# The last MLP of a block and the layer norm behind it, in another order

**Profiler page.** How to read it: one execution, slowest core, us unless ns; L and a number is a source line. 1 busy time by engine, 2 the same in 40 slices (tenths; PEclk the granted TensorE clock), 3 DMA queues, 4 the chain that set the end, 5 groups by cost and what they waited for, 6 DMA issues and landing times. The chain is left out here.

```text
span 715.2 us, 15926 instructions; the slowest of 8 cores (708.2 to 715.2 us)
## 1 busy us (share of the span) xinstructions
PE 656.9 (92%) x5873; PEld 454.2 (64%) x5873; DVE 495.1 (69%) x1122; ACT 479.1 (67%) x1282; POOL 207.4 (29%) x149
## 2 busy tenths in 40 slices
PE   3998999999889989998998898999999998998896
PEld 1446888877554468887764885656555555676574
DVE  3896788865549958887673899987868501573763
ACT  1977988885358889998833277556666786474662
POOL 0896355321609713442110223000000000531510
PEclk9999999999999999999999999999999999999999
DMA  5702333334010033333100330000000000130310
GB/s 120 222 0 61 90 92 90 90 107 137 0 30 0 0 90 91 90 90 90 32 1 0 90 86 1 1 1 1 1 1 1 1 1 0 34 105 16 91 31 11
DMA packets 27308, 35.72 MB, mean 50 GB/s; under 512 B 8456, under 2 KB 15840, under 8 KB 26592
## 3 DMA queue, kind: packets, MB, share of 16 engines
q1 hardware_dynamic: 27232, 34.71, 17.6%
HBM read 14.58 MB, written 0.20 MB: 21 GB/s over the span
## 5 line engine op out<-in xcount | busy, mean ns | idle before, releaser
L1877 DVE TENSOR_REDUCE c_mparts<-c_ps 128x1 f32<-128x512 f32 (+2 forms) x192 | 114.9, 650 | 22.7 <-PE c_ps L2096 14.7
L1998 ACT ACTIVATE c_ks<-c_ps 128x768 f32<-128x768 f32 (+2 forms) x128 | 94.2, 773 | 47.8 <-PE c_ps L2118 38.7
L1073 ACT ACTIVATE sS<-ps,mx 128x128 f32<-128x128 f32 x304 | 106.9, 379 | 18.9 <-DVE mx L723 18.8
L547 POOL TENSOR_TENSOR ta<-qk,rc 128x1024 f32<-128x1024 f32 x32 | 75.6, 2362 | 115.2 <-DVE tb L378 94.0
L723 DVE TENSOR_REDUCE mx<-ps 128x4 f32<-128x512 f32 x76 | 49.0, 685 | 46.6 <-PE ps L1275 46.6
L1200 PE MATMUL ps<-wqkv,sS 128*128 128x512 f32 x152 | 73.7, 612 | 5.0 <-DMA qks<-in_k_scale 3.3
L2096 PE MATMUL c_ps<-c_kT,c_qmT 128*128 128x512 f32 (+2 forms) x192 | 76.1, 428 | 1.9 <-ACT c_kT L1938 0.7
L2118 PE MATMUL c_ps<-c_qT,c_kT 128*128 128x384 f32 (+2 forms) x256 | 69.0, 358 | 3.9 <-ACT c_ks L1998 1.9
L1073 ACT ACTIVATION_READ_ACCUMULATOR sS<-ps,mx 128x1 f32 x304 | 66.5, 219 | 0.0
L2118 PEld LDWEIGHTS c_ps<-c_qT,c_kT 128*128 128x128 f32 x256 | 45.1, 190 | 20.6 <-ACT c_ks L1998 16.6
L1200 PEld LDWEIGHTS ps<-wqkv,sS 128*128 128x128 f32 x152 | 27.4, 194 | 42.8 <-issue 38.1
(11 more groups left out here) (201 smaller groups left out, 1517.3 us busy)
## 6 DMA issues: line engine op xcount, KB each, us to landing
vs<-v SPq DMA_DIRECT2D x38, 256.0 KB, 2.4
ve<-v SPq DMA_DIRECT2D x76, 128.0 KB, 2.4
wqkv<-in_wqkv SPq DMA_DIRECT2D x4, 768.0 KB, 5.7
rc<-in_rope_cc SPq DMA_DIRECT2D x2, 1024.0 KB, 10.2
rs<-in_rope_s SPq DMA_DIRECT2D x2, 1024.0 KB, 13.1
w<-in_w SPq DMA_DIRECT2D x4, 341.0 KB
x_tok<-in_x SPq DMA_DIRECT2D x4, 256.0 KB, 7.3
ta<-in_local_mask SPq DMA_DIRECT2D x1, 1024.0 KB, 7.1
```

What stands on the lines that cost most here:

```text
L547: nc.gpsimd.tensor_tensor(by_head(ta[:, i % 2]), by_head(qk[:, i]), rc[:, i].rearrange("p z a d -> p z (a d)").rearrange("p z (o d) -> p z ...
L1073: nc.scalar.activation(prob[:, slot(i), s, :], ps[:, score_bank(i, z), j * P:(j + 1) * P], ACT.Exp, bias=mx[:, p, s:s + 1], accum_out=rsum ...
L1877: nc.vector.tensor_reduce(mparts[:, n % 2, HG * j + h, part:part + 1], ps[:, MAX_BANK[unit], 0:width], AX_X, ALU.max).then_inc(S["c_max"], 1)
L1998: nc.scalar.activation(pr[:, step % 4, 2 * pair:2 * pair + 2, off:], ps[:, room:room + 2, off:QW], ACT.Exp, scale=float(D2) ** -0.5).then_ ...
```

**Starting point.**

| what | before |
|---|---|
| median of 3 executions | 734.97 us (723.54 to 739.58) |
| the profiled execution's own time | 716.95 us |
| its span, slowest core (core 2) | 715.2 us |
| spans of the 8 cores | 708.2 to 715.2 us |
| granted TensorE clock, core 2 (cores 1 and 7) | 0.990 (1.000) |
| busy, TensorE matmul | 656.9 us (92%) |
| busy, VectorE | 495.1 us (69%) |
| busy, ScalarE | 479.1 us (67%) |
| busy, GpSimd | 207.4 us (29%) |

**Computes.**

```python
def _layernorm(x, axis=-1, eps=1e-05):
    m = jnp.mean(x, axis=axis, keepdims=True)
    v = jnp.var(x, axis=axis, keepdims=True)
    return (x - m) / jnp.sqrt(v + eps)
...
        # end of each of the DEPTH = 2 layers, DIM = 128, HID = 341
        h = shift_token(x)
        mu = h.mean(-1, keepdims=True)
        var = h.var(-1, keepdims=True)
        h = (h - mu) / jnp.sqrt(var + 1e-05) * lg + lb
        h = h @ w1 + b1
        a, g = jnp.split(h, 2, axis=-1)
        h = a * jax.nn.gelu(g, approximate=False)
        x = x + h @ w2 + b2
...
    x = x + 0.5 * _L0_ffn_ref(_layernorm(x, axis=-1), ...)
    x = x + _L0_attn_ref(_layernorm(x, axis=-1), ...)
    x = x + 0.5 * _L0_ffn_ref(_layernorm(x, axis=-1), ...)
```

**Modification.** ScalarE copies group 3's turned tiles before gelu 8, not between gelu 8 and gelu 9. VectorE's list of gates and additions is reordered. The statistics of groups 0, 1 and 2 are aggregated inside block 1 (`ln_group`), GpSimd raises their variances to the power -0.5 there and normalizes the tiles of groups 0 and 1. Block 2 keeps the aggregation of group 3 and normalizes groups 3 and 2 on VectorE.

```diff
--- before.py
+++ after.py
@@ -83,9 +83,20 @@
 
 
 GO = (3, 0, 1, 2)
-LN_TILES = (range(4), range(4, NT), [4 * g + j for g in GO for j in range(4)], range(OWN0, NT))
+LN_TILES = (range(4), range(4, NT), range(NT - 4, NT), range(OWN0, NT))
 LN_DONE = (4, NT, 2 * NT, 2 * NT + OWN)
 LN_POOL = range(8, NT)
+LN_VECTOR = 16
+
+
+def ln_group(dve, nc, K, S, g):
+
+    dve.wait_ge(S["ln_stat"], NT + 4 * (g + 1))
+    for i in range(4 * g, 4 * g + 4):
+        nc.vector.bn_aggr(K.mv[:, i, :], K.st6[:, i, :]).then_inc(S["ln_aggr"], 1)
+    dve.wait_ge(S["ln_aggr"], NT + 4 * (g + 1))
+    four = slice(4 * g, 4 * g + 4)
+    nc.vector.tensor_scalar(K.vare[:, four], K.mv[:, four, 1], LN_EPS, None, ALU.add).then_inc(S["ln_var_early"], 1)
 
 
 def ln_vector(dve, nc, K, S, n):
@@ -475,7 +486,7 @@
         @block.gpsimd
         def _(pool):
             if which == 1:
-                pool.wait_ge(S["ln_y"], 2 * NT - len(LN_POOL) + OWN)
+                pool.wait_ge(S["ln_y"], LN_VECTOR + OWN)
             nc.gpsimd.memset(v[:, 0], 0.0).then_inc(S["v_zero"], 1)
             if which == 0:
                 nc.gpsimd.memset(floor[:, 0:1], -LEAST_SQUARES).then_inc(S["floor_set"], 1)
@@ -612,6 +623,17 @@
                     pool.wait_ge(S["rstd_part"], NGR * l + 3)
                     powers(3)
                     pool.wait_ge(S["rstd_part"], NGR * (l + 1))
+                    if l + 1 == DEPTH:
+                        for g in range(3):
+                            four = slice(4 * g, 4 * g + 4)
+                            pool.wait_ge(S["ln_var_early"], g + 1)
+                            nc.gpsimd.tensor_tensor(K.rstd[:, four], K.vare[:, four], sdh[:, 0, four],
+                                                    ALU.pow).then_inc(S["ln_rstd_early"], 1)
+                            if g < 2:
+                                pool.wait_ge(S["ln_rstd_early"], g + 1)
+                                for i in range(4 * g, 4 * g + 4):
+                                    nc.gpsimd.tensor_scalar(K.y[:, i, :], K.x[:, i, :], K.mv[:, i, 0:1], K.rstd_at(i),
+                                                            ALU.subtract, ALU.mult).then_inc(S["ln_y_pool"], 1)
 
         @block.vector
         def _(dve):
@@ -931,6 +953,8 @@
                         if which == 0:
                             dve.wait_ge(S["x_ffn"], G * (g + 1))
                             ln_stats(nc, K, S, range(G * g, G * (g + 1)))
+                            if g < 2:
+                                ln_group(dve, nc, K, S, g)
 
                 def zero_first():
 
@@ -961,14 +985,18 @@
                     aggregate(1, 3 * G, N)
                     norm_group(2)
                     gate(4)
+                    gate(5)
                     add_mlp(0)
-                    gate(5)
-                    for g in range(2, NGR):
-                        if g + 1 < NGR:
-                            norm_group(g + 1)
-                        for c in range(NC_):
-                            gate(NC_ * g + c)
-                        add_mlp(g - 1)
+                    norm_group(3)
+                    for u in range(6, 9):
+                        gate(u)
+                    add_mlp(1)
+                    gate(9)
+                    add_mlp(2)
+                    gate(10)
+                    gate(11)
+                    if l + 1 == DEPTH:
+                        ln_group(dve, nc, K, S, 2)
                 else:
                     add_attn(N - 1)
                     half_stats(N - 1)
@@ -1148,10 +1176,12 @@
                     out_ot(act, nc.scalar.copy, L, N - 1)
                     for u in range(2, 6):
                         gelu(u)
-                    for g in range(2, NGR):
-                        out_ht(g)
-                        for c in range(NC_):
-                            gelu(NC_ * g + c)
+                    out_ht(2)
+                    gelu(6)
+                    gelu(7)
+                    out_ht(3)
+                    for u in range(8, 12):
+                        gelu(u)
                 else:
                     out_ot(act, nc.scalar.copy, L, N - 1)
                     K.bring_table(nc, ACT.Sqrt)
@@ -1175,7 +1205,7 @@
 
                     if L % DEPTH == 0:
                         if which == 1:
-                            pe.wait_ge(S["ln_y"], 2 * NT - len(LN_POOL) + G * (g + 1))
+                            pe.wait_ge(S["ln_y"], LN_VECTOR + G * (g + 1))
                         elif G * g < LN_POOL[0]:
                             pe.wait_ge(S["ln_y"], G * (g + 1))
                         else:
@@ -1752,7 +1782,7 @@
 
         @block.gpsimd
         def _(pool):
-            pool.wait_ge(S["ln_y"], 2 * NT - len(LN_POOL))
+            pool.wait_ge(S["ln_y"], LN_VECTOR)
             nc.gpsimd.memset(qs[:, :, :, MROW:MROW + 2], 0.0).then_inc(S["c_zero"], 1)
             nc.gpsimd.memset(qs[:, :, :, MROW + 2:MROW + 3], 1.0).then_inc(S["c_zero"], 1)
             nc.gpsimd.memset(qs[:, :, :, MROW + 3:], 0.0).then_inc(S["c_zero"], 1)
@@ -1781,6 +1811,8 @@
         def _(dve):
             ln_vector(dve, nc, K, S, 2)
             ln_apply(dve, nc.vector, K, S, 2)
+            dve.wait_ge(S["ln_rstd_early"], 3)
+            ln_apply(dve, nc.vector, K, S, 2, range(8, 12))
             dve.wait_ge(S["c_batt"], 16)
 
             def biased(k):
@@ -2024,7 +2056,10 @@
                 kind, k, which = TURNS[t]
                 past(pe, S["c_turned"], t - 1)
                 if kind == "y":
-                    pe.wait_ge(S["ln_y"], NT - len(LN_POOL) + 4 * (k + 1))
+                    if GO[k] < 2:
+                        pe.wait_ge(S["ln_y_pool"], len(LN_POOL) + 4 * (GO[k] + 1))
+                    else:
+                        pe.wait_ge(S["ln_y"], NT - len(LN_POOL) + (4 if k == 0 else 8))
                 else:
 
                     pe.wait_ge(S["c_ks"], 2 * (k + 1))
@@ -2241,7 +2276,7 @@
 tp ht qkv v_mm squares v_out sumsq qk_out norms norm_max floor_set inv_norm own_sum own_turned half_set var_part rstd_part
 unit above q_mm cos_part sin_part o_norm to rot tq tk qt kt scores neg_max exps ptr pt pv row_sum ot wo_mm y_attn
 hid_ones h_first h_first_tp hT_first h_stat h_aggr h_var h_sd h_rstd h_norm h_tp hT w1_mm gelu gate w2_mm y_mlp
-x_first x_in ident_in x_attn x_ffn stored ln_stat ln_aggr ln_var ln_sd ln_rstd ln_y ln_y_pool
+x_first x_in ident_in x_attn x_ffn stored ln_stat ln_aggr ln_var ln_sd ln_rstd ln_y ln_y_pool ln_var_early ln_rstd_early
 c_w c_in c_batt c_on c_zero c_ones c_bias c_tp c_turned c_qkv c_biased c_cos c_sin c_rot c_hi c_qs c_ks c_lo c_v
 c_mx c_max c_mfin c_neg c_neghi c_mrow c_mlo c_q_tp c_q
 c_st c_exp c_pv c_acc c_acc_tp c_rsum c_o c_ot_tp c_ot c_proj c_xb"""
```

**Outcome.** The edit saved 1.3% of the run time.

| | before | after |
|---|---|---|
| median of 6 timed executions each | 730.38 us (723.54 to 739.58) | 715.24 us (712.45 to 739.52) |
| ratio after to before | | 0.9872, interval 0.9849 to 0.9896 |
| the profiled execution's own time | 716.95 us | 714.22 us |
| its span, slowest core | 715.2 us (core 2) | 712.4 us (core 1) |
| spans of the 8 cores | 708.2 to 715.2 us | 703.3 to 712.4 us |

The ratio leaves out executions in which one die ran disturbed, which is why it is nearer 1 than the two medians are; those of before that are left took 724 us. 1.3% of that is 9.3 us, with 7.5 to 10.9 us for the interval.

The account below looks back on a forecast made before the run. TensorE's chain was taken to bound block 1's last MLP. Terms 3.75 + 1.2 - 0.7 + 1.1 = 5.35 us, nearer 4 on cores whose clock never fell, were taken as 5 of 735; forecast 729 us, range 714 to 737.

Parts of the forecast that it names:

- TensorE waits 2.24 us for the copy; with the copy first this goes.: Block 9's product in block 1's last MLP: copying group 3 before gelu 8 removes the wait, counted as 2.2 us.
- This acts in the last MLP of block 1.: The predicted place of the change: block 1's last MLP, where two waits of TensorE, 2.24 and 1.20 us, are acted on.
- Gate 5 ahead of the additions gives most of 1.20 us; additions and aggregation between gates, about 0.7 us each, take 0.7 back.: VectorE's list in that MLP: 1.2 us gained at gate 5, 0.7 us lost to work between gates 5, 8 and 10.
- The third group's additions move forward, but this is masked by the fillers.: Before gate 10: additions fill 3.88 us on VectorE, but block 2 still waits for 38 filler transposes taking 4.31 us.
- The shorter layer norm in block 2 gives 1.1 us.: Block 2's start: aggregating 4 tiles instead of 16 saves 0.9 us, the second group's normalization 0.2 us more.
- The clock falls at the wait and costs 1.55 us.: Around block 9's product: granted clock 0.60, about 1.55 us lost; with the copy first the clock should hold.
- GpSimd's tiles could slow VectorE.: Strongest opposite case: slower VectorE and additions before gates 6, 9 and 10 hold up the MLP; 2 us slower, 737 us.

**Why the prediction was right in direction and range, and too small.**

The main cause of the measured 1.3% is that TensorE no longer waits 2.24 us, in each of the first network's two layers, for the last group's copy, which ScalarE had queued behind gelu 8. With that copy's move alone the kernel took 0.9939 of the time of before, 4.4 us less, and the stretch of each layer's MLP, measured between fixed instructions in the traces, shrank by 2.15 us. The new order of gates and additions on VectorE gives 1.6 us more, in the second layer only, read from the traces. The layer norm by groups gives next to nothing.

The forecast was 5 us less, 729 us in a range of 714 to 737; it was 9.3 us less, and the median was 715.24 us. That the median lies 14 us under the forecast and still, by 1.2 us, in the range says little of the change: of the six executions of before three took 735 to 740 us, of the six after it only one did. Point by point:

- **"TensorE waits 2.24 us for the copy; with the copy first this goes."** Right, 2.15 us measured.
- **"This acts in the last MLP of block 1."** This is the step that failed. The sum counted the wait once. The lists of ScalarE and VectorE stand in a loop over both layers, and the first layer's MLP, some 190 us earlier, had the same wait of 2.24 us. It gave another 2.15 us, or 3.8 where a clock had fallen. When the new order was kept out of the first layer, that wait came back on all 8 cores.
- **"Gate 5 ahead of the additions gives most of 1.20 us; additions and aggregation between gates, about 0.7 us each, take 0.7 back."** The wait of 1.20 us went, and VectorE's order is worth 1.6 us. The 0.7 came out near by luck: a group's additions took 2.7 us on VectorE (with the residual sum and the statistics) and its aggregation 0.5. The additions between gates cost nothing, as TensorE waited for no gate in the kernel that moved them alone. The aggregations cost 0.81 us, 0.33 and 0.27 of it in two waits of TensorE for gates: counted from the last variance sum of the second layer's MLP norm, block 2 starts after 27.78 us without them and after 28.59 with them.
- **"The third group's additions move forward, but this is masked by the fillers."** Right: after the change VectorE waits 1.57 us at the start of block 2, until the 38 fillers have run for 4.31 us.
- **"The shorter layer norm in block 2 gives 1.1 us."** 0.98 us measured: the first projection comes 3.66 us after block 2's start and not 4.64. Less the 0.81 us that the moved aggregations cost, 0.17 us is left. Alone, in the old order, the layer norm by groups made the kernel 0.43% slower: the aggregations lengthened two waits by 1.2 us in all, and the clock fell in the MLP on all 8 cores, on five of them twice.
- **"The clock falls at the wait and costs 1.55 us."** The size was right: from the last variance sum to block 2's first projection the kernel before took 37.85 us on 5 of its 8 cores and 36.18 on the others, 1.67 us. As a gain of the kernel it holds in part: with both waits filled by 18 idle transposes no clock fell there, and the kernel took 0.9997 of before's time on one chip and 0.9964, interval 0.9918 to 1.0009, on another. On that other chip the executions in which no core's mean clock was under 0.975 had a median of 713.95 us against 716.21, 2.3 us less.
- **"GpSimd's tiles could slow VectorE."** They did not: while GpSimd normalized a group's tiles, two gates in a row took 1.39 us on VectorE, against 1.40 us for two in a row with GpSimd idle, and four additions beside GpSimd's tiles took 1.12 us against 1.11.

For the second layer alone, without a fall of the clock, the terms were 2.2 + 1.2 - 0.7 + 1.1 = 3.8 us, and 3.93 was measured. With the first layer's 2.15 us the work moved off the critical path is worth 6.1 us on every core, 0.8%. Whole spans say the same. Over all executions with a clock for each core, the cores whose mean granted clock was 0.999 or 1.000 took 708.2 us on average before (32 cores), 702.2 us after the change (10 cores) and 704.5 us with the first layer left as before (21 cores): 5.9 us for the change, 2.3 of them from the first layer.

The other 3 us of the measured 9.3 lie in falls of the clock on the slowest cores or in the noise, and that is not settled. Falls at the two waits would fill them: 1.6 and 1.7 us, and the slowest core of before had both. Taking away these falls alone gave about 2 us on one chip and nothing clear of noise on the other. And a second comparison of the whole change has an interval, 0.9849 to 0.9925, that takes in 6.1 us without them.

**What to carry to other kernels.**

Before a wait is priced, count how often the edited line runs: a list written in a loop over layers moves work in each of them, and the second place can be worth as much as the one that was studied. In a list that an engine runs in order, put the copy that the next engine needs ahead of the work that waits for it anyway; that one move gave two thirds of what could be accounted for (4.3 of 6.1 us). Work moved forward off a block's start is paid where it lands: 0.98 us saved cost 0.81 us between the gates, and 1.2 us in the old order, where the additions stood ahead of the gates. And before two stretches are compared, look whether a clock fell in either: here one fall was worth 1.7 us, as much as VectorE's whole new order.

**What the runs showed of the hardware.**

A wait of 2.24 us on TensorE was enough for the clock to fall, but not always. In the first layer it did on 17 of the 32 profiled cores of the four kernels that had the wait, and on none of the 48 cores of the six in which it was gone or filled. A shorter wait was followed by a fall too: behind the 1.82 us for gate 5, with the layer norm by groups alone, on 5 of 8 cores. In the stretch of before's core 2 the granted clock was 0.60 over 4 us, so most of it at the lower level of 1.2 GHz, and four products took 3.35 us there and 1.98 us on a core without the fall.

A granted clock between the two levels was held for a long time. After the change, from 610 us to the end, some cores had a granted clock of 0.81, core 1 in every half microsecond from 620 to 628 us. Windows of core 1:

```profile
610.00:650.00 40.00, 37.47 (x358) 28.56 (x356) 23.95 (x63) 23.19 (x75) 12.57 (x13) 0.81 0.25 69
650.00:700.00 50.00, 46.50 (x392) 33.83 (x391) 30.17 (x73) 28.38 (x85) 12.49 (x11) 0.81 0.17 44
```

and of core 3, on the same die:

```profile
610.00:650.00 40.00, 35.58 (x378) 26.75 (x376) 24.54 (x63) 23.61 (x76) 12.13 (x13) 1.00 0.23 69
650.00:700.00 50.00, 43.60 (x403) 30.89 (x403) 30.92 (x76) 29.87 (x87) 12.50 (x11) 1.00 0.17 44
```

Core 1 took 319.5 us from the first projection to its end, core 3 310.3 us: 9.2 us, more than the change is worth. Cores 0, 1, 6 and 7 had it and cores 2 to 5 did not; with VectorE's order alone cores 2 to 7 had it. It is why the two profiled spans differ by 2.8 us only. The Trainium skill, page "TensorE: Matmul & The Clock Gate", part on the clock gate, describes a peak-current limit that takes a whole die to 13/16 of the full clock, 0.8125, once three of its cores run dense matmuls, and holds it while the load lasts. The level and its long hold agree with these windows. That the whole die is taken does not, as cores 2 and 3 stayed at 1.00 beside 0 and 1, and the measurement decides. Nor was the load new at 610 us: TensorE of core 0 was busy for 142.45 of the 150 us from 450 to 600, at 1.00, and for 83.83 of the 90 us from 610 to 700, at 0.81.
